# Attention with its probabilities turned by DMA transposes instead of on TensorE

### Which function is being tuned?

```python
Q = _conv(x, Wq, 1)
K = _conv(x, Wk, r)
V = _conv(x, Wv, r)
...
attn = jnp.einsum('bhnd,bhmd->bhnm', Qh, Kh) * scale + bias
attn = jax.nn.softmax(attn, axis=-1)
out = jnp.einsum('bhnm,bhmd->bhnd', attn, Vh)
out = out.transpose(0, 1, 3, 2).reshape(b, c, h, w)
p = _conv(out, Wproj, 1)
...
```

### Which lines change?

The exponential's shift now holds the logarithm of 4096, so the probabilities come out scaled. ScalarE copies them to fp16 in their natural layout, GpSimd subtracts for the low part, and one DMA transpose per unit, issued by SyncE, turns both parts (128 x 2,048 fp16) into the layout that the product with the values reads. The TensorE transposes and the two PSUM evictions after them are gone, and their two banks become a third score slot. Scores are three products of parts with 64 contraction rows: the even head's matmuls use rows 0 to 63, the odd head's rows 64 to 127, issued alternately, the odd head half a unit behind. Queries are no longer copied across partitions. The reciprocal sums are spread by matmuls with a broadcast weight, and several small operations change engines.

```diff
-    k_scr = nc.dram_tensor("k_scr", (B, NH, 2, DK, NR), F32, kind="Internal").ap()
+    k_scr = nc.dram_tensor("k_scr", (B, CT, 2, P, NR), F32, kind="Internal").ap()
...
-        q_x = sb("q_x", [P, 2, 2, CH], F32R)
-        q_y = sb("q_y", [P, 2, 2, CH], F32R)
-        probs = sb("probs", [P, 2, NR])
-        pt_hi = sb("pt_hi", [P, 2, 2, MT, CH], F16)
-        pt_lo = sb("pt_lo", [P, 2, 2, MT, CH], F16)
-        neg_max = sb("neg_max", [P, 2])
-        shift = sb("shift", [P, 2])
-        ones = sb("ones2", [P, P])
+        q_hi = sb("q_hi", [P, 2, CH], F32R)
+        q_lo = sb("q_lo", [P, 2, CH], F32R)
+        probs = sb("probs", [P, S, NR])
+        p_nat = sb("p_nat", [P, N4, 2, NR], F16)
+        pt = sb("pt", [P, 2, 2, 2, MT, CH], F16)
...
-        s_ps = [psum(f"s_ps{i}", 2) for i in range(2)]
-        t_ps = [psum(f"t2_ps{i}") for i in range(2)]
+        s_ps = [psum(f"s_ps{i}", 2) for i in range(S)]
...
+                def turn(c, p, k):
+                    pair = CP * c + p
+                    if k == 0:
+                        wait(sp, pv_sum, pair - 1)
+                        sp.sem_inc(loads, 1)
+                    sp.wait_ge(lo_done, PU * pair + k + 1)
+                    sp.sem_inc(loads, 1)
+                    sp.dma_start_transpose(pt[:, p % 2, k % 2, :, :, (k // 2) * P:(k // 2 + 1) * P
+                                              ].rearrange("p s t n -> p (s t) n"),
+                                           p_nat[:, k % N4].rearrange("p s m -> p (s m)")
+                                           ).then_inc(turned[k % N4], 16)
...
+                def phase(c, cm, p, k):
+                    unit = PU * (CP * c + p) + k
+                    if there(unit, UNITS):
+                        if k == 0:
+                            pe.wait_ge(k_landed[p % 2], 32 * (CP // 2 * c + p // 2) + 32)
+                            pe.wait_ge(q_lo_done, CP * c + p + 1)
+                        wait(pe, exp_done, unit - 2)
+                    new = (k % 2, p % 2, k // 2, 0, slot(cm, p, k), there(unit, UNITS))
+                    old = (1 - k % 2, (p if k else p - 1) % 2, (k - 1) // 2 % NT, 1, slot(cm, p, k - 1),
+                           there(unit - 1, UNITS))
+                    for n, (q, part) in enumerate(((q_hi, 0), (q_lo, 0), (q_hi, 1))):
+                        for hh, par, nt, m, s, on in (new, old):
+                            if on:
+                                own = slice(hh * DK, (hh + 1) * DK)
+                                mm = nc.tensor.matmul(s_ps[s][:, m * CH:(m + 1) * CH],
+                                                      q[own, par, nt * P:(nt + 1) * P],
+                                                      k_sb[own, par, part, m * CH:(m + 1) * CH],
+                                                      start=(n == 0), stop=(n == 2))
+                    if there(unit - 1, UNITS):
+                        mm.then_inc(scores_ready, 1)
...
-                def scores(c, p, k):
-                    unit, hh, nt = PU * (CP * c + p) + k, k // NT, k % NT
-                    if k == 0:
-                        pe.wait_ge(k_landed[p % 2], 32 * (CP // 2 * c + p // 2) + 32)
-                    if nt == 0:
-                        pe.wait_ge(q_doubled[p % 2][hh], 32 * (CP // 2 * c + p // 2) + 32)
-                    wait(pe, exp_done, unit - 1)
-                    ps = s_ps[k % 2]
-                    for n, q in enumerate((q_x, q_y)):
-                        for m in range(NR // CH):
-                            mm = nc.tensor.matmul(ps[:, m * CH:(m + 1) * CH],
-                                                  q[:, p % 2, hh, nt * P:(nt + 1) * P],
-                                                  k_sb[:, p % 2, hh, m * CH:(m + 1) * CH],
-                                                  start=(n == 0), stop=(n == 1))
-                    mm.then_inc(scores_ready, 1)
-                def turn(unit, k):
-                    pe.wait_ge(exp_done, unit + 1)
-                    for half in range(2):
-                        wait(pe, pt_lo_done, 2 * unit - 1 + half)
-                        for i in range(MT // 2):
-                            m = half * (MT // 2) + i
-                            mm = nc.tensor.transpose(t_ps[half][:, i * P:(i + 1) * P],
-                                                     probs[:, k % 2, m * P:(m + 1) * P], ident[:, :])
-                        mm.then_inc(turned, 1)
...
+                def spread_inv(c, p):
+                    pair = CP * c + p
+                    if p < 2:
+                        wait(pe, proj_done, CT * (c - 1) + (1, 3)[p])
+                    else:
+                        wait(pe, proj_done, CT * c)
+                    wait(pe, spread_done, pair)
+                    pe.wait_ge(inv_done, pair + 1)
+                    for nt in range(NT):
+                        for hh in range(2):
+                            mm = nc.tensor.matmul(g_ps[hh * DK:(hh + 1) * DK, nt * P:(nt + 1) * P],
+                                                  inv[:, p % 2, nt, hh:hh + 1].to_broadcast([P, DK]),
+                                                  ident[:, :], start=True, stop=True, skip_group_check=True)
                     mm.then_inc(spread_sum, 1)
...
-                def pt_split(c, p, k):
-                    pair = CP * c + p
-                    unit = PU * pair + k
-                    if k == 0:
-                        wait(act, pv_sum, pair - 1)
-                    for half in range(2):
-                        act.wait_ge(turned, 2 * unit + half + 1)
-                        nc.scalar.mul(
-                            pt_hi[:, p % 2, k // NT, half * (MT // 2):(half + 1) * (MT // 2),
-                                  (k % NT) * P:(k % NT + 1) * P],
-                            t_ps[half].rearrange("p (t n) -> p t n", n=P), P_SCALE).then_inc(pt_hi_done, 1)
...
+                def exps(c, cm, p, k):
+                    pair = CP * c + p
+                    unit = PU * pair + k
+                    s = slot(cm, p, k)
+                    if k == 0:
+                        wait(act, inv_done, pair - 1)
+                    act.wait_ge(shift_done, unit + 1)
+                    wait(act, lo_done, unit - 2)
+                    nc.scalar.activation(probs[:, s, :], s_ps[s][:, :], ACT.Exp, bias=shift[:, s:s + 1],
+                                         accum_out=sums[:, p % 2, k // 2, k % 2:k % 2 + 1]).then_inc(exp_done, 1)
+                def p_hi(c, cm, p, k):
+                    pair = CP * c + p
+                    act.wait_ge(exp_done, PU * pair + k + 1)
+                    wait(act, turned[k % N4], 16 * (PU // N4 * pair + k // N4))
+                    nc.scalar.copy(p_nat[:, k % N4, 0, :], probs[:, slot(cm, p, k), :]).then_inc(hi_done, 1)
...
+                def peak(c, cm, p, k):
                     unit = PU * (CP * c + p) + k
-                    for half in range(2):
-                        dve.wait_ge(pt_hi_done, 2 * unit + half + 1)
-                        at = (slice(None), p % 2, k // NT, slice(half * (MT // 2), (half + 1) * (MT // 2)),
-                              slice((k % NT) * P, (k % NT + 1) * P))
-                        nc.vector.scalar_tensor_tensor(
-                            out=pt_lo[at], in0=t_ps[half].rearrange("p (t n) -> p t n", n=P), scalar=P_SCALE,
-                            in1=pt_hi[at], op0=ALU.mult, op1=ALU.subtract).then_inc(pt_lo_done, 1)
...
+                def p_lo(c, cm, p, k):
+                    pool.wait_ge(hi_done, PU * (CP * c + p) + k + 1)
+                    nc.gpsimd.tensor_tensor(p_nat[:, k % N4, 1, :], probs[:, slot(cm, p, k), :],
+                                            p_nat[:, k % N4, 0, :], ALU.subtract).then_inc(lo_done, 1)
...
```

More of the change, by code:

```diff
@@ L1 @@
+import math
 from contextlib import ExitStack
@@ L274, in _ @@
                             for part, src in enumerate((k_hi, k_lo)):
[L275 to L278, removed]
+                                act.dma_start(k_dst[b, part, u * 2 + j], src[:, :, :].bitcast(F32)
+                                              ).then_inc(k_stored, 16)
                     act.wait_ge(vrow_sum, b + 2)
@@ L375, in attention @@
     PAIRS, UNITS, TILES = CHUNKS * CP, CHUNKS * CP * PU, CHUNKS * CT
-    assert PU == 2 * NT and CT == 4
+    S, N4, RING = 3, 4, 6
+    assert PU == 2 * NT and CT == 4 and (CHUNKS - 5) % S == 0
     SCALE = float(DK) ** -0.5
@@ L436, in attention @@
         k_landed = [sem(f"k_landed{i}") for i in range(2)]
-        v_landed = [sem(f"v_landed{i}") for i in range(2)]
+        v_landed = sem("v_landed")
         q_sum = sem("q_sum")
@@ L444, in attention @@
         shift_done = sem("shift_done")
-        ones_made = sem("ones_made")
         exp_done = sem("exp_done")
-        turned = sem("turned")
-        pt_hi_done = sem("pt_hi_done")
-        pt_lo_done = sem("pt_lo_done")
+        hi_done = sem("hi_done")
+        lo_done = sem("lo_done")
```

(257 more changed lines are left out.)

241 lines of the change are left out of this document (61 added, 180 removed).

### What does the profiler show before the change?

One profiled execution on the slowest core, in us unless ns is written; L12 is line 12 of the kernel. 1 busy time (PEld: TensorE's weight loads), 2 busy tenths in 40 slices (PEclk: granted clock), 3 DMA queues, 4 the chain that ended last, 5 costly groups with the idle time before them and its releaser, 6 DMA issues. The chain is left out here.

```text
span 4685.7 us, 85700 instructions
## 1 busy us (share of the span) xinstructions
PE 4495.1 (96%) x26648; PEld 3334.5 (71%) x26648; DVE 3403.4 (73%) x5152; ACT 3024.3 (65%) x5235; POOL 1224.9 (26%) x1475
## 2 busy tenths in 40 slices
PE   7999997899999999999999999999999999999798
PEld 6787876677777777777777777777777777777576
DVE  2202012888888888888888888888888888889454
ACT  2101011777777777777777777777777777777597
POOL 5444542111111111222221111111111112221474
PEclk9999998999999999999999999999999999999887
DMA  4222222323322223223322232223322322332697
GB/s 139 78 74 76 74 78 90 100 88 95 103 97 90 92 94 101 92 92 99 101 92 92 92 103 91 91 94 100 99 92 94 100 95 91 95 105 77 219 393 262
DMA packets 278098, 507.63 MB, mean 108 GB/s; under 512 B 43408, under 2 KB 92560, under 8 KB 277904
## 3 DMA queue, kind: packets, MB, share of 16 engines
q1 hardware_dynamic: 225616, 480.62, 31.1%
q10 hardware_dynamic: 52288, 25.18, 2.2%
HBM read 346.30 MB, written 92.28 MB: 94 GB/s over the span
## 5 line engine op out<-in xcount | busy, mean ns | idle before, releaser
L686 ACT ACTIVATE pt_hi<-t_ps 128x512 f16<-128x512 f32 x2048 | 1112.2, 594 | 728.2 <-PE t_ps L594 639.6
L781 DVE TENSOR_REDUCE neg_max<-s_ps 128x1 f32<-128x1024 f32 x1024 | 1252.2, 1223 | 351.9 <-PE s_ps L582 329.4
L766 DVE SCALAR_TENSOR_TENSOR pt_lo<-t_ps,pt_hi 128x512 f16<-128x512 f32 x2048 | 1305.5, 679 | 39.7 <-ACT pt_hi L686 35.5
L698 ACT ACTIVATE probs<-s_ps,shift 128x1024 f32<-128x1024 f32 x1024 | 1143.6, 1117 | 126.8 <-DVE shift L785 57.1
L594 PE MATMUL t_ps<-ident,probs 128*128 128x128 f32 x8192 | 1082.7, 275 | 68.7 <-ACT probs L698 65.6
L594 PEld LDWEIGHTS t_ps<-ident,probs 128*128 128x128 f32 x8192 | 929.8, 141 | 279.9 <-DVE pt_lo L766 125.1
L855 POOL TENSOR_TENSOR inv_wide<-inv,ones 128x128 f32<-128x128 f32 x512 | 194.7, 402 | 2289.5 <-DVE inv L803 1241.3
L582 PE MATMUL s_ps<-k_sb,q_x 128*128 128x512 f32 x2048 | 695.1, 420 | 4.5 <-DMA q_y<-q_x 4.5
L582 PE MATMUL s_ps<-k_sb,q_y 128*128 128x512 f32 x2048 | 646.6, 397 | 0.0
L610 PE MATMUL pv_ps<-pt_hi,v_sb 128*64 128x512 f16 x4096 | 624.8, 385 | 0.0
L582 PEld LDWEIGHTS s_ps<-k_sb,q_x 128*128 128x128 f32 x2048 | 344.8, 189 | 205.6 <-issue 161.5
(11 more groups left out here) (98 smaller groups left out, 6099.6 us busy)
## 6 DMA issues: line engine op xcount, KB each, us to landing
k_sb<-k_scr SPq DMA_DIRECT2D x256, 512.0 KB, 3.9
v_sb<-v_scr SPq DMA_DIRECT2D x128, 512.0 KB, 3.4
x_in<-x SPq DMA_DIRECT2D x63, 1024.0 KB, 7.8
x_in<-x SPq DMA_DIRECT2D x128, 256.0 KB, 3.3
q_x<-q_y SPq DMA_DIRECT2D x256, 128.0 KB, 2.2
q_y<-q_x SPq DMA_DIRECT2D x256, 128.0 KB, 2.3
p_scr<-proj SPq DMA_DIRECT2D x128, 256.0 KB, 2.0
p_in<-p_scr SPq DMA_DIRECT2D x32, 1024.0 KB, 9.0
```

The costliest lines, as they stand in the source:

```text
L686: nc.scalar.mul(pt_hi[:, p % 2, k // NT, half * (MT // 2):(half + 1) * (MT // 2), (k % NT) * P:(k % NT + 1) * P], t_ps[half].rearrange("p ...
L698: nc.scalar.activation(probs[:, k % 2, :], s_ps[k % 2][:, :], ACT.Exp, bias=shift[:, k % 2:k % 2 + 1], accum_out=sums[:, p % 2, k % NT, k ...
L766: nc.vector.scalar_tensor_tensor(out=pt_lo[at], in0=t_ps[half].rearrange("p (t n) -> p t n", n=P), scalar=P_SCALE, in1=pt_hi[at], op0=ALU. ...
L781: nc.vector.tensor_reduce(neg_max[:, b], s_ps[k % 2][:, :], AX.X, ALU.max, negate=True).then_inc(max_done, 1)
```

### How fast was the old version?

| | |
|---|---|
| median of 3 runs | 4681.97 us (4676.48 to 4692.84) |
| profiled execution | 4687.46 us, span 4685.7 us |
| TensorE busy (matmul) | 4495.1 us, 96% |
| VectorE, ScalarE, GpSimd busy | 3403.4, 3024.3, 1224.9 us |
| DMA | 507.63 MB, mean 108 GB/s |

### What was predicted before the run?

TensorE was taken to bound the attention loop at 3.45 us per unit, then GpSimd at about 2.9: 1,024 x 0.55 = 565 us less, about 4120 us. Unpriced DMA transposes raised this to 4180 us, range 3990 to 5200.

### Did it help?

The edit cost 7.5% of the run time.

The change made the kernel slower: 5036.35 us (median of 4 runs, 5029.65 to 5047.37) against 4687.41 us (4 runs), a ratio of 1.0753 (95% interval 1.0732 to 1.0774). 4180 us had been forecast, in a range that ended at 5200, with a chance of 0.30 for slower.

What follows compares the result with a forecast made beforehand.

Steps and rivals of the forecast that it cites:

- What bounded the kernel before: Attention loop: TensorE bounds it, 983 of 1000 us busy, 3.45 us per unit, about 3,535 us over 1,024 units.
- The step that failed: Attention loop: with transposes off TensorE, GpSimd becomes the limit at about 2.9 us per unit, 565 us less in all.
- The low price: DMA transpose of 512 KB per unit, priced at the loads' rate: 1.6 us of all sixteen engines.
- The slower alternative: Attention loop: transposes run one after another on one queue, 3.9 us per unit, about 5140 us; slower overall 0.30.
- The GpSimd term: Attention loop: 1,024-wide subtraction 2.47 us per unit, 2.8 us with two 512-wide ones per pair, about 2.9 with gaps.
- The latency of the transposes: Attention loop, rival from the experiments: 5.1 us to landing, four buffers and wait order set the limit; no chance given.

### Why was the prediction wrong?

**What bounded the kernel before** was read rightly. TensorE was busy for 983 of 1000 us of the attention loop, and a unit of 128 queries of one head took 3.45 us. The change did free TensorE, and VectorE and ScalarE too: after it they are busy for 752, 525 and 600 of 1000 us of the loop.

**The main cause of the slowdown is that the sixteen DMA engines became the limit.** After the change their packets fill 1.05 of the engines' time in the loop, against 0.30 before. A transpose of 512 KB costs 2.99 us of all sixteen engines, the other transfers 1.0 us per unit, together 4.0 us where TensorE had bounded a unit at 3.45; the unit takes 3.8 us (packets overlap a little, so the sum can pass it). In the loop no packet was under way in only 4% of the time, against 64% before. With half of each transpose left out the kernel took 4128 us in place of 5036; with a plain copy of the same bytes in rows of 4 KB, 4089 us; with nearly all of the key loads taken out and every transpose kept, 4696 us.

**The step that failed** is that with the transposes off TensorE GpSimd "becomes the limit, at about 2.9 us" per unit. The runs showed the DMA engines as the limit, with 4.0 us of work per unit. The DMA transposes were priced beside this step and not in it: 1.6 us at the loads' rate or 3.9 us at the price of a small packet, from which only a lean above 4120 us was taken. Two things were wrong in that.

- The other transfers were left out of the sum, though the DMA share of 0.30 of 3.45 us per unit, 1.0 us, stood in the rows of the kernel before. Transposes and loads share the same engines. With the loads in the sum even 1.6 us gave 2.6 us, close under GpSimd, and any price over 1.9 us made the DMA the limit.
- The low price came from loads whose packets average about 2 KB. The transpose moves 256-byte pieces, over 2,000 of them, and the small packet's price was the better guide, if too high: 3.9 us estimated from 31 ns a packet, 2.99 us measured (24 ns a packet in the trace). A plain copy of the same bytes in such pieces, without turning, cost 2.51 us; in rows of 4 KB 1.13 us. So about three quarters of what the transpose costs above the copy in rows of 4 KB is the small pieces and the rest the turning, which no row of the kernel before could show.

The Trainium skill points the other way in two places. In the Trainium skill, "Advanced Engine Details and Errata", section "X-Bar Transpose (TRN2)", says that "TRN2 transpose DMAs are as fast as regular DMAs", and expects 350 to 400 GB/s. This case disagrees: 512 KB in 2.99 us of the engines' time is 175 GB/s, 2.6 times the time of a plain copy in rows of 4 KB, though only a fifth more than that of a plain copy in the same 256-byte pieces. In the Trainium skill, "DMA: Bandwidth & Descriptors", section "Why small descriptors are slow (HBM only)", says that transfers between SBUF and SBUF don't suffer from small descriptors. The plain copies here disagree as well: 2.51 us against 1.13 us for the same bytes, and 4631 us against 4089 us for the kernel.

**The slower alternative** that the prediction named, transposes one after another on one queue at 3.9 us each and 5140 us in all, came close to the 5036 us by luck: 3.9 us was too much for a transpose, and the 1.0 us of other transfers that it left out made up for it. The range held the measured time through this alternative alone. Nor was one queue the reason. With the loads of keys and values moved to another engine's queue the kernel still took 4978 us, and the issues of the transposes that were left grew from a mean of 2.85 to 3.15 us. With only 8 of 1,024 key columns loaded again, and as many DMAs in the same order, the kernel took 4696 us, and the median issue of the unchanged transposes fell from 2.98 to 2.38 us. So the time of an issue follows the load of the engines. Transposes issued from two queues were not tried.

**The GpSimd term** was a little high: the 1,024-wide subtraction took 2.14 us (2.47 estimated). Where the DMA was no longer the limit, with plain copies in rows of 4 KB in place of the transposes, a unit took 2.88 us and the kernel 4089 us; the forecast was 2.9 us and 4120 us. That is what the rest of the change is worth without the price of the transposes. The agreement doesn't show that GpSimd is the limit there: per unit GpSimd is busy for 2.43 us and TensorE, which had been put at about 2.3 us, for 2.58 us. What holds that kernel at 2.88 us stays open.

**The latency of the transposes**, with four buffers before them, was a rival explanation. It falls by the plain copies in 256-byte pieces that took the transposes' place: they landed in 6.1 us against 5.1 us, and the kernel was 406 us faster.

### What carries over to other kernels?

Work that moves from TensorE to a DMA moves to an engine with a budget of its own: multiply the DMA share of the stage by the time of a unit, add the new transfers at the price of their piece size and not of their bytes, and compare the sum with the unit. When the forecast gives two prices for one transfer and one of them makes another engine the limit, the price is the forecast: work out the time for each and let the range follow. A wait of ScalarE for a buffer that a DMA gives back may be latency, the issuing queue or the engines; cutting bytes that have nothing to do with that DMA, as when only 8 of 1,024 key columns were loaded again, tells the engines from the other two. A queue that is always issuing proves little by itself: compare the issues with their shortest, and by sum or mean, since the median of 0.62 us hid that nearly half of the plain copies in 256-byte pieces took over 1 us to issue.

### What did the runs show of the hardware?

- A DMA transpose holds the queue that issues it: median 2.98 us for 512 KB in the changed kernel (1.32 us at its shortest), 2.38 us with nearly all key loads taken out, 1.23 us for 256 KB. A plain copy of 512 KB took a median of 0.47 us in rows of 4 KB. In 256-byte pieces it took 0.62 us, but 1.38 us on average, and the values' load behind it 2.48 us in place of 0.38.
- A 256-byte packet took one engine 24.0 ns in a transpose and 20.8 ns in a plain copy (means in the loop).
- TensorE's granted clock fell after the engine had been kept waiting. Busy time, clock and DMA share of after around one such gap:

```profile
1995.00:2001.30 6.30, 0.00 (x0) 0.00 (x0) 0.43 (x1) 1.69 (x4) 0.20 (x1) 0.75 1.07 267
2002.90:2005.30 2.40, 2.40 (x14) 0.92 (x12) 1.50 (x2) 2.07 (x4) 2.40 (x2) 0.57 0.00 0
2016.80:2018.40 1.60, 1.58 (x14) 0.59 (x12) 1.53 (x4) 1.17 (x3) 1.60 (x2) 1.00 0.84 167
```

After this gap without a matmul the clock of the second stretch was at 0.57 on average, close to the lower of its two levels (1.2 of 2.4 GHz), and twelve matmuls of the product with the values took 2.44 us; at 1.00 later they took 1.49 us. TensorE is busy for 75% of the loop, and the loop's clock rose from 0.87 to 0.96 when half of each transpose was left out, with TensorE's work per unit unchanged: the low clock follows from the wait for the DMA.
